# An attention and lookup-table feed-forward layer on eight cores: index words moved to other turns, halved stack copies, ramp subtractions from GpSimd to VectorE, a lead of 11 turns

## Chip, cores and metric

One Trainium2 chip, all eight cores, each with two of the sixteen batches and the same weights; no core talks to another. The metric is the device time in microseconds of the slowest core.

## The reference

```python
x = x + xattn(layernorm(x), ctx, mask, mask, Wq, bq, Wk, bk, Wv, bv)   # x, ctx: (16, 256, 512)
x = x + ffn(layernorm(x), lut, gate_idx, up_idx, down_idx)
# xattn, 16 heads of 16 rows each, over 512 positions:
dot = einsum('bhdt,bhds->bhts', q, k) / sqrt(16)
mask = target_mask[:, :, :, None] * source_mask[:, :, None, :]
dot = mask * dot - (1 - mask) * 1e6
out = einsum('bhts,bhds->bhdt', softmax(dot) * mask, v)
# ffn: every weight is one of 16 table entries
w(idx) = lut[idx];  h = silu(x @ w(gate).T) * (x @ w(up).T);  out = h @ w(down).T
```

## The kernel before

Two jobs run side by side for the first 197 us of the profiled execution, then the feed-forward layer runs alone.

The attention goes through 2 batches of 32 turns; a turn is one piece of 128 keys by 512 queries for two heads. In a turn TensorE computes the scores (`ps_t`), ScalarE the exponential (`probs`), and in every other turn TensorE multiplies the exponentials of four heads with the values (`values`, into `ps_o`), after the scores of the next piece. The softmax needs a maximum for each query beforehand: the same scores are computed a first time the other way round (a "step", in `ps_s`, a ring of two places), VectorE takes the maxima (`maxima`, L905), and eight steps (a quarter of a batch) make one `max` entry, which VectorE splits and ScalarE's queue sends by DMA into the rows of `qs` (`max_rows`, L453). Steps lead the turns by LEAD = 12; `FIRST_STEPS` says which turns of the ramp hold one step and which two.

The lookup job decodes the weights. GpSimd's queue loads indices (`load_indices`, L573, three buffers); ScalarE makes words of them (`make_words`, L432, 33 of 512 columns); SP's queue spreads each pair of words over partitions (`spread_words`, L415, four DMAs, two buffers); VectorE makes one-hot bits (`hot`, L916, two instructions for a group k), TensorE looks up (`look_up`, L1172, 16 matrix products, mostly one look per turn) and ScalarE stores the weights (L766). `words_turn(k)` gives the turn in which ScalarE makes words k; GpSimd issues load k + 3 in the same turn, behind those words. `make_words` for an even k waits until the spread of two groups before has landed, because it overwrites its source. ScalarE's order in a turn is: exponential, `max_rows` if any, weights of the look, preparations, words.

q, k and v are projected by TensorE, biased and masked by VectorE (`take_rows`, L874). q and k are cut in a high and a low part: ScalarE rounds (`raise_part`), VectorE masks the bits (`cut_high`, L860), and a subtraction gives the rest (`cut_low`, L438). In the prologue TensorE stacks the parts with selection matrices (`stack_pairs`, L1195 to L1197, two pairs of heads) and ScalarE copies the stacks to `qs` and `ks` (`take_stack`, L733). The second halves of q and k in the ramp are subtracted by GpSimd and stacked by SP's DMAs, together with mask rows that GpSimd's queue spreads (`spread_mask`, L422). GpSimd also multiplies the values with the mask (`mask_values`, L585), and in each half batch sends the inverse sums through DRAM (`send_inverse`, `spread_inverse`, `store_rows`, L625 to L653), after which SP loads the rows for the feed-forward layer (`load_group`, L512).

Every engine works strictly in its own order; TensorE's is written in `FIRST` for the prologue and in `entries_of`, `looks_at` and `body` for the turns:

```python
if not early: fill(made[0])                      # a step of a later turn
if m % 8 == 0: values(previous); wait(max_in)    # quarter end
wait(exp_done, m); pair_scores(ps_t, ...)        # scores of turn m
look_up(looks[0]); fill(made[1])
if pp == 0 and j > 0: values(g - 1)              # even turns
```

## Time and profile before

| what | us |
|---|---|
| median of three runs | 293.19 |
| the three runs | 292.35, 293.19, 305.33 |
| the profiled execution | 292.06 |
| its span on the slowest core, from first to last instruction | 290.3 |
| spans of the eight cores | 286.7 to 290.3 |
| TensorE busy | 272.9 (94%) |
| VectorE, ScalarE, GpSimd busy | 197.6, 146.7, 77.7 |

The profile is that of one execution, on the slowest core. TensorE's matrix products are pipelined and their ends are modelled, so a start after a start is the safer reading. The run of 305.33 was a disturbed one. All times below are microseconds from the start of the span.

### The profile page before, as it was taken

To read this page: it belongs to the slowest core of one execution; us is meant where nothing else is said; L and a number is where in the kernel's file an instruction comes from. 1 tells how busy PE (TensorE), PEld (TensorE's weight loads), DVE (VectorE), ACT (ScalarE), POOL (GpSimd) and SP (SyncE) were. 2 spreads that over 40 slices of the span, in tenths; PEclk is the share of its full clock that TensorE was granted. 3 is DMA by queue.
4 is the path that set the end of the run, shared out by engine and by line. 5 is a ranking of instruction groups with operands and counts; after the bars stand their busy time and mean duration, and the time that the engine had idled before them with its cause. 6 is when DMAs were issued, how large, how long until landed. Compare 5 with 4: busy or idle time off the path is not lost.

```text
span 290.3 us, 6153 instructions; the slowest of 8 cores (286.7 to 290.3 us)
## 1 busy us (share of the span) xinstructions
PE 272.9 (94%) x2448; PEld 141.8 (49%) x2448; DVE 197.6 (68%) x331; ACT 146.7 (51%) x221; POOL 77.7 (27%) x114
## 2 busy tenths in 40 slices
PE   8999769889899999999999997999899999999995
PEld 2456423233245333333333332446788656888764
DVE  6689898988976977998989975830564551444311
ACT  1373556656766768787787887686111020111100
POOL 7490570041331315473131610131240000000000
PEclk9999989999999999999999999999999999999999
DMA  6938699934399456789876686221113010000001
GB/s 140 251 83 271 209 244 318 300 105 173 110 272 273 136 181 208 178 264 289 239 215 202 225 268 208 67 67 50 47 36 111 0 37 37 0 3 2 0 36 37
DMA packets 23132, 42.75 MB, mean 147 GB/s; under 512 B 4716, under 2 KB 6964, under 8 KB 23104
## 3 DMA queue, kind: packets, MB, share of 16 engines
q1 hardware_dynamic: 16384, 27.73, 29.4%
q0 software_dynamic: 5024, 13.69, 18.0%
q10 hardware_dynamic: 1696, 0.94, 1.2%
q8 instruction: 19, 0.31, 0.5%
q14 instruction: 9, 0.07, 0.1%
HBM read 16.84 MB, written 2.51 MB: 67 GB/s over the span
## 4 chain that ended last, share of the span: by engine, by line
PE 63%; DVE 11%; DMA 9%; issue 8%; SPq 3%; ACT 2%; POOL 2%; ACTq 1%; DVEq 0%; POOLq 0%
PE ps_j L1172 10%; PE ps_u L1332 9%; PE ps_d L1349 9%; PE ps_g L1332 9%; PE ps_s L1180 6%; PE ps_o L1241 5%; DVE mx L905 4%; DVE onehot L916 3%; PE ps_t L1180 3%; PE ps_o L1250 3%; DMA spread<-words 3%; PE ps_s L1155 3%; DMA den_rows<-rden 2%; SPq L415 2%; DMA rows<-den_rows 1%
## 5 line engine op out<-in xcount | busy, mean ns | idle before, releaser
L905 DVE TENSOR_REDUCE mx<-ps_s 128x2 f32<-128x1024 f32 x64 | 76.7, 1219 | 5.7 <-PE ps_s L1180 5.3
L759 ACT ACTIVATE probs<-ps_t 128x1024 f32<-128x1024 f32 x64 | 65.5, 1023 | 27.5 <-PE ps_t L1180 27.2
L1172 PE MATMUL ps_j<-onehot,diag 128*32 128x512 fp8e4 (+1 forms) x1008 | 66.4, 384 | 5.4 <-DVE onehot L916 4.1
L916 DVE TENSOR_SCALAR onehot<-spread,bits 128x1024 uint32<-128x1024 uint32 (+1 forms) x66 | 48.6, 774 | 4.6 <-DMA spread<-words 3.0
L766 ACT ACTIVATE w<-ps_j 128x512 f16<-128x512 f32 (+1 forms) x63 | 37.6, 597 | 7.0 <-PE ps_j L1172 6.1
L1172 PEld LDWEIGHTS ps_j<-onehot,diag 128*32 128x32 f16 x1008 | 21.4, 96 | 39.3 <-issue 16.6
L810 ACT ACTIVATE sil<-ps_g,scales 128x256 f32<-128x256 f32 (+1 forms) x22 | 10.4, 473 | 49.3 <-PE ps_g L1332 46.2
L1241 PE MATMUL ps_o<-probs,vt 128*17 128x512 f32 x256 | 34.2, 609 | 0.1
L1180 PE MATMUL ps_s<-ks,qs 64*128 64x512 f32 x128 | 31.2, 487 | 2.4 <-DVE mx L905 2.1
L1332 PE MATMUL ps_u<-xt,w 128*128 128x256 f16 (+1 forms) x264 | 32.4, 273 | 1.0 <-DVE hf L1113 1.0
L1332 PE MATMUL ps_g<-xt,w 128*128 128x256 f16 (+1 forms) x264 | 32.4, 273 | 0.0
L573 POOL DMA_DIRECT2D idx_sb<-idx x33 | 21.4, 649 | 40.9 <-ACT words L432 40.9
L1180 PE MATMUL ps_t<-qs,ks 64*128 64x512 f32 x128 | 28.5, 442 | 3.1 <-DMA qs<-mt 1.9
L1180 PEld LDWEIGHTS ps_s<-ks,qs 64*128 64x128 f32 x128 | 11.9, 183 | 33.9 <-issue 18.5
L1332 PEld LDWEIGHTS ps_u<-xt,w 128*128 128x128 f16 (+1 forms) x264 | 26.0, 100 | 4.8 <-DVE hf L1113 1.3
L1332 PEld LDWEIGHTS ps_g<-xt,w 128*128 128x128 f16 (+1 forms) x264 | 26.0, 100 | 3.2 <-issue 0.2
L1113 DVE SCALAR_TENSOR_TENSOR hf<-sil,scales,ps_u 128x256 f32<-128x256 f32 (+1 forms) x22 | 10.5, 479 | 25.0 <-PE ps_u L1332 25.0
L1349 PE MATMUL ps_d<-w,ht 128*128 128x512 f16 (+3 forms) x132 | 25.5, 352 | 0.0
L1180 PEld LDWEIGHTS ps_t<-qs,ks 64*128 64x128 f32 x128 | 12.0, 184 | 20.5 <-issue 10.0
L432 ACT ACTIVATE words<-idx_sb 128x512 uint16<-128x512 int32 (+1 forms) x33 | 20.3, 621 | 2.8 <-DMA idx_sb<-idx 2.8
L1349 PEld LDWEIGHTS ps_d<-w,ht 128*128 128x128 f16 (+1 forms) x132 | 12.9, 98 | 11.6
L1129 DVE SCALAR_TENSOR_TENSOR res<-ps_d,scales,xg 128x512 f32<-128x512 f32 (+1 forms) x4 | 2.7, 682 | 15.9 <-PE ps_d L1349 15.9
(145 smaller groups left out, 234.7 us busy)
## 6 DMA issues: line engine op xcount, KB each, us to landing
spread<-words SPq DMA_DIRECT2D x64, 256.0 KB, 4.6
idx_sb<-idx POOLq DMA_DIRECT2D x32, 256.0 KB, 4.7
ks<-kp SPq DMA_DIRECT2D x12, 128.0 KB, 3.2
qs<-qp SPq DMA_DIRECT2D x12, 128.0 KB, 3.9
xn<-x SPq DMA_DIRECT2D x2, 512.0 KB, 4.1
cm<-ctx SPq DMA_DIRECT2D x2, 512.0 KB, 9.0
num<-o_sb SPq DMA_DIRECT2D x32, 32.0 KB
rows<-x POOLq DMA_DIRECT2D x4, 256.0 KB, 3.7
```

Of the source, the lines that this page charges most:

```text
L432: eng.activation(words[:, j % 2, at:at + n], idx_sb[:, k % IDXS, 0:n], ACT.Exp, scale=LN2).then_inc(words_rdy, 1)
L573: pool.dma_start(idx_sb[:, k % IDXS, 0:group_width(k)], idx[:, k * GROUP:k * GROUP + group_width(k)]).then_inc(idx_in[k % IDXS], 16)
L759: act.activation(probs[:, g % 2, 2 * pp:2 * pp + 2, :], ps_t[:], ACT.Exp, scale=0.25).then_inc(exp_done, 1)
L766: act.activation(w[:, part, k * GROUP:k * GROUP + group_width(k)], look_place(n)[:, 0:group_width(k)], ACT.Copy).then_inc(look_out, 1)
L905: dve.tensor_reduce(mx[:, s % 2, col:16:8], place_of(("step", b, n)), X, ALU.max).then_inc(ring_out, 1)
L916: ins = dve.tensor_scalar(onehot[:, k % 2, t, :, 0:n], half, (3, 1)[t], bits16[:].bitcast(U32), (ALU.logical_shift_left, ALU.logical_shift ...
L1113: dve.scalar_tensor_tensor(out=hf[0:w, i % 2, :], in0=sil[0:w, i % 2, :], scalar=scales[0:w, 1:2], in1=ps_u[0:w, i % 2, 0:GT], op0=ALU.mul ...
L1172: ins = pe.matmul(look_place(n)[Q * g:Q * g + Q, 0:wide], diag[:, part, e, :], ones[:, e // 2:2 * wide:2], start=e == 0, stop=e == LQ - 1)
L1180: ins = pe.matmul(ps[:, hp, :], left[rows, half, pair, at:at + P].bitcast(F32R), right[rows, half, pair, :].bitcast(F32R), start=True, sto ...
L1241: ins = pe.matmul(ps_o[32 * i:32 * i + DW, :], vt[:, par, half, j, h0 + i, :], probs[:, g % 2, i, :], start=(j == 0), stop=(j == 3))
L1332: ins = pe.matmul(ps[0:wide, i % 2, 0:GT], w[:, wp, c:c + wide], xt[:, par, part, k, :], start=first, stop=end)
L1349: ins = pe.matmul(down_place(t, cols), ht[0:wide, i, part, t * P:(t + 1) * P], w[0:wide, wp, c + cols.start:c + cols.stop], start=(i == 0 ...
```

## The change

- `words_turn`: of four words in eight turns, before in turns 4n and 4n + 1; now in turns 2, 4, 6 and 7 of eight (turns 2, 4 and 6 have values, 7 is ahead of a quarter's end). In the ramp words 6 move from turn 4 to 2, words 7 from 5 to 4.
- First stacks: ScalarE copies each of the first two stacks pair by pair; steps 0 to 3 wait for the first pair of both, step 4 for all. The mask's transposition stands before the stacks, and the tables' first seven instructions on VectorE stand before q's rows.
- Ramp: the two subtractions of q's and k's second halves go from GpSimd to VectorE, that of q into turn 0; GpSimd's second `mask_values` goes from before turn 0 to turn 5.
- LEAD = 11: turn 12 of the first batch holds one step instead of two, every later step comes a turn later, and so do the `max` entries from the third on.
- GpSimd issues loads 3 to 5 before its ten mask DMAs; SP issues the second batch's context in turn 3 instead of before the ramp's stacks; ScalarE makes the lookup diagonals before words 3.

```diff
-LEAD = 12
+LEAD = 11
-FIRST_STEPS = (... (21,), (22,), (23, 24))
+FIRST_STEPS = (... (21,), (22,), (23,))
-MAX_TURNS = ((6, 13, 20, 28), (4, 12, 20))
+MAX_TURNS = ((6, 13, 21, 29), (5, 13, 21))
-    return ([("q", 0, 0), ("k", 0, 0), ("qs", 0, 0), ("ks", 0, 0), ("mask", 0, 0)] + steps
+    return ([("q", 0, 0), ("k", 0, 0), ("mask", 0, 0), ("qs", 0, 0), ("ks", 0, 0)] + steps
 def words_turn(k):
-    return spread_turn(k // 2) - 2 + k % 2
+    j = k // 2
+    return spread_turn(j) - (4, 2 if j % 2 else 3)[k % 2] if j > 2 else k % 2
...
# SP
             load_rows(1)
-            load_context(1, 1)
             stack(0, 2, 0)
+                    if turn == 3 and not last:
+                        load_context(1, 1)
...
# GpSimd
             for k in range(IDXS):
                 load_indices(k)
+            for k in range(IDXS, 2 * IDXS):
+                load_indices(k)
...
-            for k in range(IDXS, FIRST_GROUPS):
-                load_indices(k)
-            for k in range(FIRST_GROUPS, FIRST_GROUPS + IDXS - 1):
-                load_indices(k)
             mask_values(0, 0, 0)
...
             load_indices(FIRST_GROUPS + IDXS - 1)
-            for cuts, name in enumerate("kq"):
-                cut_low(pool, (name, 0, 1), 2 + cuts)
-            mask_values(0, 0, 1)
+                    if b == 0 and turn == 5:
+                        mask_values(0, 0, 1)
...
# ScalarE
                 name, _, s = e
+                out = {"ks": ks, "qs": qs}[name]
+                if s == 0:
+                    act.wait_ge(half_stacked, 1 + (name == "ks"))
+                    act.activation(out[:, 0, 0, :].bitcast(F32R), place_of(e)[:, 0, :], ACT.Copy).then_inc(half_taken, 1)
                 filled(act, e)
-                act.activation({"ks": ks, "qs": qs}[name][:, s // 2, 2 * (s % 2):2 * (s % 2) + 2, :].bitcast(F32R),
-                               place_of(e), ACT.Copy).then_inc(ring_act, 1)
+                first = int(s == 0)
+                act.activation(out[:, s // 2, 2 * (s % 2) + first:2 * (s % 2) + 2, :].bitcast(F32R),
+                               place_of(e)[:, first:2, :], ACT.Copy).then_inc(ring_act, 1)
...
# VectorE
             mask_high()
+            table_scale()
+            table_picked()
             dve.wait_ge(bias_in, 16)
             take_rows(0, 0, 0, "q")
...
             cut_low(dve, ("q", 0, 0), 0)
+            full(("mask", 0, 0))
+            dve.tensor_copy(mcol...)
             cut_high(("k", 0, 0), 1)
             cut_low(dve, ("k", 0, 0), 1)
-            table_scale()
-            table_picked()
-            take_rows(0, 0, 1, "k")
             table_parts()
             table_diagonals()
-            full(("mask", 0, 0))
-            dve.tensor_copy(mcol...)
+            take_rows(0, 0, 1, "k")
...
+            take_rows(0, 0, 1, "q")
             cut_high(("k", 0, 1), 2)
-            take_rows(0, 0, 1, "q")
-            cut_high(("q", 0, 1), 3)
+            cut_low(dve, ("k", 0, 1), 2)
...
+                    if m == 0 and not last:
+                        cut_high(("q", 0, 1), 3)
+                        cut_low(dve, ("q", 0, 1), 3)
...
# TensorE
+                    if s == 0 and pair == 0:
+                        ins.then_inc(half_stacked, 1)
...
+                    elif (b, n) == (0, 0):
+                        pe.wait_ge(half_taken, 2)
+                    elif b == 0 and n in (4, QTURNS):
                         drained(pe, ("ks", b, s))
                         drained(pe, ("qs", b, s))
```

VectorE at the start of the turns, before (`o_sb` and `rows` are the second halves of k and q, `onehot` the bits of look-ups 0 and 1, `mx` the maxima):

```order
L916 TENSOR_SCALAR onehot<-spread,bits 128x1024 x2
L860 TENSOR_SCALAR o_sb<-o_sb 128x512
L874 SCALAR_TENSOR_TENSOR rows<-ps_o,b_sb,mb 128x512
L860 TENSOR_SCALAR rows<-rows 128x512
L905 TENSOR_REDUCE mx<-ps_s 128x2
L916 TENSOR_SCALAR onehot<-spread,bits 128x1024 x2
L905 TENSOR_REDUCE mx<-ps_s 128x2 x2
```

And now:

```order
L922 TENSOR_SCALAR onehot<-spread,bits 128x1024 x2
L880 SCALAR_TENSOR_TENSOR rows<-ps_o,b_sb,mb 128x512
L866 TENSOR_SCALAR o_sb<-o_sb 128x512
L441 TENSOR_TENSOR o_sb<-o_sb 128x512
L911 TENSOR_REDUCE mx<-ps_s 128x2
L922 TENSOR_SCALAR onehot<-spread,bits 128x1024
L866 TENSOR_SCALAR rows<-rows 128x512
L441 TENSOR_TENSOR rows<-rows 128x512
L922 TENSOR_SCALAR onehot<-spread,bits 128x1024
L911 TENSOR_REDUCE mx<-ps_s 128x2 x2
```

The two rows of L441 are GpSimd's former subtractions; the cut of q stands behind a maximum and a one-hot of group 1 instead of ahead of them.

ScalarE at the start of the second batch, turns 32 to 35, before (`probs` is a turn's exponential, `w` the weights of a look, `words` the index words):

```order
L714 ACTIVATE o_sb<-ps_o 128x512
L759 ACTIVATE probs<-ps_t 128x1024
L766 ACTIVATE w<-ps_j 128x512
L432 ACTIVATE words<-idx_sb 128x512
L759 ACTIVATE probs<-ps_t 128x1024
L766 ACTIVATE w<-ps_j 128x512
L432 ACTIVATE words<-idx_sb 128x512
L759 ACTIVATE probs<-ps_t 128x1024
L766 ACTIVATE w<-ps_j 128x512
L759 ACTIVATE probs<-ps_t 128x1024
L766 ACTIVATE w<-ps_j 128x512
```

And now, turns 32 to 36:

```order
L715 ACTIVATE o_sb<-ps_o 128x512
L765 ACTIVATE probs<-ps_t 128x1024
L772 ACTIVATE w<-ps_j 128x512
L765 ACTIVATE probs<-ps_t 128x1024
L772 ACTIVATE w<-ps_j 128x512
L765 ACTIVATE probs<-ps_t 128x1024
L772 ACTIVATE w<-ps_j 128x512
L435 ACTIVATE words<-idx_sb 128x512
L765 ACTIVATE probs<-ps_t 128x1024
L772 ACTIVATE w<-ps_j 128x512
L765 ACTIVATE probs<-ps_t 128x1024
L772 ACTIVATE w<-ps_j 128x512
```

The words of turns 32 and 33 are gone from there; the next ones stand in turn 34, which has values.

GpSimd's queue in the second batch, from behind the mask rows of turn 0 to turn 17, before (`idx_sb` index loads, `den_rows` and `rows` the inverse sums and the rows they scale, `xmid` the rows stored for the feed-forward layer):

```order
L573 DMA idx_sb<-idx 128x512 x6
L625 DMA den_rows<-rden 64x64
L632 DMA rows<-x 128x512
L639 DMA rows<-den_rows 128x1x512
L573 DMA idx_sb<-idx 128x512
L648 TENSOR_TENSOR rows<-num,rows 128x512
L650 TENSOR_TENSOR rows<-rows 128x512
L653 DMA xmid<-rows 128x512
L573 DMA idx_sb<-idx 128x512 x2
```

And now:

```order
L577 DMA idx_sb<-idx 128x512 x4
L624 DMA den_rows<-rden 64x64
L631 DMA rows<-x 128x512
L577 DMA idx_sb<-idx 128x512
L638 DMA rows<-den_rows 128x1x512
L577 DMA idx_sb<-idx 128x512
L647 TENSOR_TENSOR rows<-num,rows 128x512
L649 TENSOR_TENSOR rows<-rows 128x512
L652 DMA xmid<-rows 128x512
L577 DMA idx_sb<-idx 128x512
```

Two of the six index loads now stand ahead of the mask rows, and the last of the four waits for the words of turn 7, where the last of the six waited for those of turn 9.

## Rows read from the trace of the kernel before

**Rows 1.** Two stretches (busy time of each engine, granted clock, DMAs), core 4:
```profile
core 4: us, PE busy (x) PEld busy (x) DVE busy (x) ACT busy (x) POOL busy (x), PEclk, DMA share, GB/s
...
41.00:44.50 3.50, 3.50 (x26) 0.88 (x26) 3.43 (x4) 0.60 (x1) 1.07 (x2) 0.52 0.96 297
...
179.00:186.00 7.00, 4.78 (x66) 1.86 (x66) 6.83 (x13) 4.46 (x8) 0.55 (x1) 1.00 0.20 72
```

**Rows 2.** Order of time, prologue, VectorE (start us, us, engine, line; idle in brackets):
```profile
11.63 0.75 DVE L874 SCALAR_TENSOR_TENSOR rows<-ps_s,b_sb,mb 128x512 f32<-128x512 f32 x1 [0.30 <-PE ps_s L1155]
...
13.13 0.43 DVE L860 TENSOR_SCALAR rows<-rows 128x512 uint32<-128x512 uint32 x1
...
14.14 0.68 DVE L438 TENSOR_TENSOR q<-rows 128x512 fp32r<-128x512 f32 x1
...
15.99 0.17 DVE L936 TENSOR_SCALAR lut_b<-lut_b 128x16 f32<-128x16 f32 x1
...
17.40 0.75 DVE L874 SCALAR_TENSOR_TENSOR o_sb<-ps_t,b_sb,mb 128x512 f32<-128x512 f32 x1
...
19.79 9.14 DVE L905 TENSOR_REDUCE mx<-ps_s 128x2 f32<-128x1024 f32 x8
```

**Rows 3.** Order of time, ramp, turns 0 to 3, three engines:
```profile
34.97 2.53 DVE L860 TENSOR_SCALAR rows<-rows 128x512 uint32<-128x512 uint32 x1 [0.76 <-ACT rows L705]
...
35.90 1.30 POOL L438 TENSOR_TENSOR o_sb<-o_sb 128x512 f32<-128x512 f32 x1
...
38.55 2.29 DVE L916 TENSOR_SCALAR onehot<-spread,bits 128x1024 uint32<-128x1024 uint32 x2
...
38.81 1.48 POOL L585 TENSOR_TENSOR vt<-vt,mcol 128x512 f32<-128x512 f32 x1
...
40.99 1.90 PE L1172 MATMUL ps_j<-onehot,diag 128*32 128x512 fp8e4 x16 [1.81 <-DVE onehot L916]
...
43.03 1.40 DVE L916 TENSOR_SCALAR onehot<-spread,bits 128x1024 uint32<-128x1024 uint32 x2
...
44.48 0.50 PE L1180 MATMUL ps_t<-qs,ks 64*128 64x512 f32 x2
```

**Rows 4.** DMAs: index load 6, all loads of 0:45, all spreads (KB, us to landing):
```profile
DMA to landing us min/median/max: 10.1/10.1/10.1
...
idx_sb<-idx POOLq DMA_DIRECT2D x9, 256.0 KB, 6.4
...
spread<-words SPq DMA_DIRECT2D x64, 256.0 KB, 4.6
```

**Rows 5.** Order of time, TensorE, three places where it waited:
```profile
58.54 0.50 PE L1180 MATMUL ps_t<-qs,ks 64*128 64x512 f32 x2 [1.43 <-DMA qs<-mt]
...
76.30 0.50 PE L1180 MATMUL ps_s<-ks,qs 64*128 64x512 f32 x2 [1.05 <-DVE mx L905]
...
181.33 1.05 PE L1172 MATMUL ps_j<-onehot,diag 128*32 128x512 fp8e4 x16 [1.77 <-DVE onehot L916]
```

**Rows 6.** Order of time, TensorE, scores of turns 33 to 36:
```profile
127.72 0.46 PE L1180 MATMUL ps_t<-qs,ks 64*128 64x512 f32 x2
...
129.61 0.50 PE L1180 MATMUL ps_t<-qs,ks 64*128 64x512 f32 x2
...
132.27 0.40 PE L1180 MATMUL ps_t<-qs,ks 64*128 64x512 f32 x2
...
133.91 0.40 PE L1180 MATMUL ps_t<-qs,ks 64*128 64x512 f32 x2
```

**Rows 7.** Chain that ended last, second batch (start us, us, what):
```profile
148.89 0.54 POOL idx_sb L573
...
149.81 6.48 DMA den_rows<-rden
...
164.82 2.46 DMA xmid<-rows
...
169.97 8.13 DMA spread<-words
```

21 lines of the change are left out of this document (11 added, 10 removed).

## The prediction

> **What bounds the kernel now.** I read the table of stretches first. TensorE works in nearly every stretch, so the whole is bound by TensorE except where it stands still, and a change of order is worth only those places. Two stretches stand out: 41 to 44.5 us (busy throughout, but the granted clock is 0.52: the lower level, 1.2 GHz) and 179 to 186 us (4.78 of 7.0 us busy) [rows 1]. Next I read the order of time in the prologue and ahead of 41 us, then what TensorE waited for longest, then where the scores of one turn start after those of the turn before, and last the chain of waits behind the gap at 180 us.
>
> In the prologue the chain is VectorE's: take q's rows at 11.63, cut, subtract; TensorE stacks, ScalarE copies the stacks, step 0 follows, and from 19.79 eight maxima of 1.14 us each (9.14 / 8) without a gap [rows 2]. In the ramp, VectorE's cut of q's rows took 2.53 us from 34.97 and the one-hots from 38.55 took 2.29 us for two, where the next two took 1.40; GpSimd ran its subtraction (1.30) and its product of values and mask (1.48) beside them [rows 3]. TensorE's look-up of turn 2 waited 1.81 us for that one-hot, began at 40.99 and ran at the lower clock; the scores of turn 3 start only at 44.48 [rows 1, 3]. Later TensorE waits 1.43 us for the maxima's DMA (turn 8), 1.05 us for a maximum (turn 14) and 1.77 us for a one-hot at 181.33 [rows 5]. In between it is short of fractions only: of two turns without values, the one whose index words ScalarE makes lasts 1.89 us (127.72 to 129.61), the one without words 1.64 (132.27 to 133.91) [rows 6].
>
> **The change part by part.** All sums are made against the profiled execution, 292.06 us, whose span of 290.3 leaves 1.8 us around it; the undisturbed runs of before lie at 292.35 and 293.19, and the latter is the median, 1.1 above it.
>
> *Prologue.* Seven table instructions move ahead of q's rows. They took from 15.99 to 17.40, 1.41 us; 0.3 us of that falls into an idle piece in front of 11.63, so q's chain starts 1.1 us later [rows 2]. Against this, stacks are copied in halves: step 0 waits for two half copies instead of two whole ones, and the mask's transposition and copy leave the place between the stacks and step 0. I take half of the delay as regained: 0.5 us lost. The ends are 1.1 lost (no cover at all) and 0.3 gained (both whole copies shortened by half, so step 0 waits for TensorE alone). Nothing hides it, since the eight maxima start behind step 0. GpSimd's ten mask DMAs now stand behind three index loads that wait for words; they have until the mask spreads at 33 us, and I count nothing; landing later they would hold those spreads, and turn 6's step behind them, one for one.
>
> *Ramp, turns 0 to 2.* VectorE now does, behind the first pair of one-hots (end 33.2, now 33.7): q's rows 0.67, cut and subtraction of k 0.33 + 0.68, maximum 1.14, one-hot 0.65, cut and subtraction of q 0.33 + 0.68, one-hot 0.65 (from start to start; 0.68 is the same subtraction's price on VectorE in the prologue, and a free cut took 0.43 there [rows 2]; a free pair of one-hots took 1.40 [rows 3]). The sum is 5.1, so the second one-hot is ready at 38.9 instead of 40.9. The two subtractions cost VectorE 1.4 us and give back 2.1 (2.53 less 0.43) and 0.8 (2.29 against 1.40). TensorE's look-up of turn 2 then starts at about 39 with a gap of 0.3 us. With that gap I expect the granted clock to stay at its upper level, so the look-up and the values behind it cost about 1.0 us each instead of the 3.5 us together from 40.99 to 44.48; if it falls all the same, 1.5 of this is lost. Scores of turn 3: about 40.9, a gain of 3.6 net of the prologue.
>
> *Ramp, turn 2 to 5.* Here part is given back. Index words 6 move from turn 4 to turn 2, between two exponentials of ScalarE. ScalarE gets there at about 41.0. Their load is still issued behind the mask spreads, at about 35.9. In the trace that load took 10.1 us to land, beside a median of 6.4 for nine index loads in this stretch [rows 4]; the loads of the context and its mask, which lay on the same DMA engines, now come only in turn 3, on SP's queue between a spread and the stacks for turn 12, which have eight turns to spare. I take 6.4, so it lands at 42.3, ScalarE stands 1.3 us, and the exponential of turn 3 and the scores of turn 4 are late by 1.0. VectorE is then just behind as well: it has four maxima in turns 3 and 4, which would have cost TensorE 0.5 us and now lie inside that wait. Left at turn 5 and at turn 8: 2.5 us. The wait for the maxima's DMA before turn 8 stays, since that DMA is issued behind the scores of turn 7 in both kernels. The ends for the whole ramp are 1.0 lost (load as slow as before, see the first rival) and 4.1 gained.
>
> The Trainium skill, SBUF — State Buffer, section "Who interferes with whom", says that VectorE and GpSimd share a pair of ports, that whichever instruction takes it first keeps it for its whole length, and that a VectorE subtraction with both inputs in SBUF counts against a GpSimd instruction that reads SBUF. The trace agrees with it in the two places of [rows 3]. It also speaks against the change: GpSimd's second product of values and mask is only moved, to turn 5, where it meets other one-hots. By that rule it would cost up to its 1.48 us again; I put it at nothing.
>
> Without that page the row says the same: the product at 38.81 cost the one-hots 0.9 us [rows 3]. In turn 5 VectorE has about as much time left before TensorE asks for the next one-hot, so I count 0, with 0.9 as the other end.
>
> *Lead 11.* One step leaves turn 12 and one comes into turn 20 of the second batch. VectorE has one maximum less (1.14 us) before turn 14, where TensorE waited 1.05 for it [rows 5]; TensorE saves the step's 0.4 there and pays 0.35 at the end. Gain 1.1, ends 0.3 and 1.5.
>
> *Words beside values.* A turn without values that held words lasted 0.25 us longer (1.89 against 1.64) [rows 6]. Of eight turns two are like that, so 0.5 us in eight turns and 2.5 from turn 14 to 55; in the first batch projections cover part of it: 2.0. A turn with values lasts 1.0 us more (129.61 to 132.27 is 2.66, against 1.64), four times what the words cost, so I count them as covered there; if they were not, the 0.25 would come back. Ends 0.7 and 2.8.
>
> *Tail.* In the second batch GpSimd sat on an index load (148.89) before it could send the inverses at 149.81; that DMA, with two index loads and a spread around it, took 6.48 us, and from there the chain runs to the middle rows' store (164.82 + 2.46), the spread held behind it on SP's queue (last piece 169.97 + 8.13) and the one-hot [rows 7], for which TensorE stood 1.77 us [rows 5]. Now those loads are issued two turns earlier, so the inverses leave at about 148.0 and should land in some 4.5 us. The spread gains about 4 us, more than the 1.77 it has to. What is late next is ScalarE's exponential at 1.6 us a turn. I count 1.8 for the wait, 0.5 for turns 24 and 25 without words, and 0.35 against for the added step: 2.0, ends 0.5 and 3.0.
>
> Sum: 2.5 + 1.1 + 2.0 + 2.0 = 7.6, so 292.06 - 7.6 = 284.5 for an execution like the profiled one, and with the median lying a little above it 285.2.
>
> **The rivals.** First, the early words: if load 6 takes its 10.1 us again, it lands at 46.0, 3.7 later than I take, and ScalarE, which can't run the next exponential past it, holds TensorE for all of that. Time 285.2 + 3.6 = 288.8. For it speaks the only measurement of this very load [rows 4]; against it, the context's loads have gone.
>
> Second, the moves don't do what they say: words beside values meet other waits, or the spread before the tail stays late because as many bytes are in flight. Then 0.7 and 0.5 remain of 2.0 and 2.0: 288.0. For it speaks that TensorE's printed waits in the middle are small.
>
> Third, better: load 6 lands in time and the words give their upper end: 282.8.
>
> Fourth, slower: words 2j now stand four turns behind the spread of j - 2, which must have landed before they overwrite its source; until now it was six. Four turns are some 9 us, a spread is issued over 3 us and lands behind its last piece, leaving an estimated 2 us in the tightest group. The median landing was 4.6 [rows 4], but the piece issued at 169.97 took 8.13 [rows 7]. If landings were like that one throughout, the eleven later groups would wait on ScalarE by some 1.5 us each (8.1 - 4.6 - 2), and the time would be 285.2 + 16.5 = 301.7; it turns slower than before from 0.7 us each (7.6 / 11), by over 2% from 1.2. Of seventeen spreads I found one that slow.
>
> **How the numbers follow.** Forecast 0.45, with a range of its own of 283 to 287.5; first rival 0.20; second 0.18; third 0.12; fourth 0.05. Two per cent of 293.19, about what a measurement of this kernel can tell from no change, is 5.9 us, so faster means under 287.3. The forecast is under it in six cases of seven, the third case always, the first two in one of four: 0.39 + 0.12 + 0.09 = 0.60. Slower by over 2%: the fourth, 0.05. Within: 0.35. The range of eight in ten runs from 281.8, 1 us under the third case, to 290.8, 2 us over the first rival.
>
> **What would show it.** Right: VectorE's cut of q's rows in the ramp at 0.4 us, the look-up of turn 2 at about 39.5 with the granted clock at 1.0 after it, turn 3's scores at about 41; in the second batch turns 33 and 34 at 1.65 and 2.6; no wait on a one-hot near 180, feed-forward starting near 190 instead of 197.2. Wrong: step 0 later than 20.4; ScalarE idle before words 6 for over 3 us; ScalarE waiting for spreads before words in later turns; a TensorE stretch under full clock in the ramp.

## The result, and the profile after

The changed kernel takes 294.81 us (median of 7 runs) where the kernel before takes 293.19: a ratio of 1.0083, 95% interval 1.0042 to 1.0123. It is slower by 0.8%, inside the 2% band, and above the forecast's range. The ratio compares undisturbed runs alone (five of the seven, median 294.77), so it is not the quotient of the two medians. The execution that was profiled took 295.12 us. The time is that of the slowest core, and its cores are (span, mean granted clock):

```profile
core 0: 287.7 us, clock 0.988
core 1: 289.9 us, clock 0.992
core 2: 287.7 us, clock 0.994
core 3: 290.5 us, clock 0.988
core 4: 288.7 us, clock 0.988
core 5: 293.3 us, clock 0.983
core 6: 288.2 us, clock 0.993
core 7: 290.8 us, clock 0.987
```

The core shown ahead of the prediction, core 4, became 1.6 us shorter (290.3 to 288.7); another one is now the slowest, and seven of the eight lost clock. So the two kernels are compared by stretch and on all cores. The table gives the time from the start of one turn's scores to the start of another's. "Sum" is what the forecast's terms come to in that stretch (gain positive).

| stretch | sum | core 4, before to after | gain | median of 8 cores, before to after | gain |
|---|---|---|---|---|---|
| start to turn 0 | -0.5 | 32.84 to 33.13 | -0.3 | 32.81 to 33.73 | -0.9 |
| turns 0 to 3 | +4.1 | 11.64 to 7.63 | +4.0 | 10.97 to 7.61 | +3.4 |
| turns 3 to 7 | -1.1 | 9.83 to 11.36 | -1.5 | 10.39 to 11.37 | -1.0 |
| turns 7 to 10 | 0 | 10.25 to 13.93 | **-3.7** | 10.14 to 13.66 | **-3.5** |
| turns 10 to 16 | +1.1 | 19.27 to 18.25 | +1.0 | 19.27 to 18.27 | +1.0 |
| turns 28 to 34 | 0 | 14.50 to 15.95 | **-1.4** | 14.64 to 16.02 | **-1.4** |
| turns 16 to 28 and 34 to 56 | +2.0 | 80.72 to 79.49 | +1.2 | 80.71 to 79.11 | +1.6 |
| turns 56 to 63 | +2.0 | 17.72 to 15.53 | +2.2 | 15.52 to 15.52 | **0** |
| sum | +7.6 | | +1.5 | | -0.8 |

On core 4 the gains that were forecast are there, near their size but for that of the words (1.2 of 2.0). Two stretches that were priced at nothing take 5.1 us back. Core 5, the slowest now, loses 5.0 us in turns 7 to 10 (10.01 to 14.98) and 3.8 in turns 28 to 34 (14.67 to 18.49).

The ramp first, in order of time on core 4 (VectorE's cut of q's rows and its subtraction, then TensorE's look-up of turn 2 and the scores of turn 3), answering [rows 3]:

```profile
36.95 0.43 DVE L866 TENSOR_SCALAR rows<-rows 128x512 uint32<-128x512 uint32 x1
37.42 0.69 DVE L441 TENSOR_TENSOR rows<-rows 128x512 f32<-128x512 f32 x1
...
38.92 1.05 PE L1181 MATMUL ps_j<-onehot,diag 128*32 128x512 fp8e4 x16 [0.40 <-DVE onehot L922]
...
40.76 0.50 PE L1189 MATMUL ps_t<-qs,ks 64*128 64x512 f32 x2
```

The cut takes 0.43 us instead of 2.53, the wait for the one-hot is 0.40 instead of 1.81, the look-up runs at 1.05 instead of 1.90 (granted clock 1.00 from 40 to 44 us, where it was 0.52 [rows 1]), and turn 3 starts 3.7 us earlier. Then the scores of turn 8, and turns 29 to 32, TensorE on core 4:

```profile
57.84 0.80 PE L1189 MATMUL ps_t<-qs,ks 64*128 64x512 f32 x2 [2.93 <-DMA qs<-mt]
58.57 1.90 PE L1181 MATMUL ps_j<-onehot,diag 128*32 128x512 fp8e4 x16
...
119.58 0.28 PE L1234 MATMUL ps_s<-ident,mx 128*16 128x128 f32 x1
121.20 0.50 PE L1189 MATMUL ps_s<-ks,qs 64*128 64x512 f32 x2 [1.34 <-DVE mx L911]
...
127.63 0.50 PE L1189 MATMUL ps_t<-qs,ks 64*128 64x512 f32 x2 [0.81 <-DMA qs<-mt]
```

The wait for the maxima's DMA at turn 8 is 2.93 us, not 1.43 [rows 5]; over the eight cores it is 2.93 to 3.97 where it was 1.20 to 1.92. The first instructions behind it are long (0.80, 1.90): the granted clock is 0.50 from 57.8 to 62 us. The step of turn 30 waits 1.33 to 1.34 us on all eight cores, which none did before. At turn 32 core 5 waits 1.97 us for the same DMA, and the granted clock is 0.53 from 130.8 to 134.4 us:

```profile
130.87 0.79 PE L1189 MATMUL ps_t<-qs,ks 64*128 64x512 f32 x2 [1.97 <-DMA qs<-mt]
131.59 1.90 PE L1181 MATMUL ps_j<-onehot,diag 128*32 128x512 fp8e4 x16
```

The page, that of core 5, says it in one group, TensorE's scores, whose idle time in front is 8.5 us, 6.4 of it ended by that DMA (3.1 and 1.9 on the page before, that of core 4), and its clock row has a 5 behind turn 8 and an 8 behind turn 32 among the nines:

```profile
PEclk9999999959999999998999999999999999999999
...
L1189 PE MATMUL ps_t<-qs,ks 64*128 64x512 f32 x128 | 28.8, 447 | 8.5 <-DMA qs<-mt 6.4
```

Why the transfer lands late shows in the table of stretches, core 4, after (columns as in [rows 1]; the last two are the DMA engines' busy share and GB/s):

```profile
32.00:36.00 4.00, 2.77 (x25) 1.09 (x25) 3.97 (x6) 2.75 (x4) 3.03 (x6) 1.00 0.50 161
40.00:44.00 4.00, 3.85 (x38) 1.21 (x32) 4.00 (x5) 3.13 (x5) 0.55 (x1) 1.00 1.00 330
...
52.00:56.00 4.00, 2.91 (x30) 0.74 (x28) 3.85 (x8) 2.15 (x3) 1.95 (x2) 1.00 1.05 299
56.00:58.00 2.00, 0.16 (x2) 0.16 (x2) 1.44 (x4) 0.60 (x1) 1.72 (x4) 0.74 0.93 318
58.00:60.00 2.00, 2.00 (x18) 0.59 (x18) 0.00 (x0) 1.02 (x1) 0.26 (x1) 0.50 0.54 201
```

and before, core 4:

```profile
32.00:36.00 4.00, 2.43 (x24) 0.87 (x22) 3.24 (x5) 2.72 (x4) 3.00 (x7) 1.00 0.46 150
...
56.00:60.00 4.00, 2.57 (x30) 0.71 (x28) 3.43 (x7) 2.01 (x3) 1.44 (x3) 1.00 0.46 174
```

From 40 us on the DMA engines have no gap in either kernel (0.95 to 1.05 in every stretch of 4 us up to 56). Before, the maxima's DMA is issued at 54.76, as this stretch ends; after, at 52.57, in the middle of it. The context and its mask, 0.75 MB that used to go out at 33 us where the engines were half busy, now go out at 43.7 into the full stretch.

### The profile page after: what moved, and what is told of

It reads as the page before. It is cut to its first block, busy times and chain, and to the rows that moved or that the text cites. A ratio compares the mean times of both kernels' runs of the same rounds, so it can differ in the third digit from the quotient of the medians.

```text
span 293.3 us, 6157 instructions; the slowest of 8 cores (287.7 to 293.3 us)
## 1 busy us (share of the span) xinstructions
PE 272.1 (93%) x2448; PEld 142.3 (48%) x2448; DVE 197.6 (67%) x333; ACT 150.1 (51%) x223; POOL 74.2 (25%) x112
## 4 chain that ended last, share of the span: by engine, by line
PE 64%; DVE 11%; DMA 9%; issue 8%; SPq 2%; ACTq 2%; ACT 2%; POOL 1%; DVEq 0%
PE ps_j L1181 13%; PE ps_u L1345 9%; PE ps_d L1362 9%; PE ps_g L1345 8%; PE ps_s L1189 7%; PE ps_o L1254 5%; DMA qs<-mt 5%; PE ps_t L1189 4%; DVE mx L911 3%; DVE onehot L922 3%; DMA idx_sb<-idx 2%; PE ps_s L1164 2%; DMA lut_b<-lut 2%; PE ps_s L1159 1%; PE ps_g L1362 1%
## 5 line engine op out<-in xcount | busy, mean ns | idle before, releaser
L1181 PE MATMUL ps_j<-onehot,diag 128*32 128x512 fp8e4 (+1 forms) x1008 | 68.1, 392 | 2.0 <-DVE onehot L922 1.7
L922 DVE TENSOR_SCALAR onehot<-spread,bits 128x1024 uint32<-128x1024 uint32 (+1 forms) x66 | 50.5, 801 | 1.8 <-PE ps_s L1181 0.8
L577 POOL DMA_DIRECT2D idx_sb<-idx x33 | 20.1, 610 | 65.2 <-ACT words L435 64.5
L1254 PE MATMUL ps_o<-probs,vt 128*17 128x512 f32 x256 | 33.2, 594 | 0.1
```

The costliest lines, as they stand in the source:

```text
L577: pool.dma_start(idx_sb[:, k % IDXS, 0:group_width(k)], idx[:, k * GROUP:k * GROUP + group_width(k)]).then_inc(idx_in[k % IDXS], 16)
L922: ins = dve.tensor_scalar(onehot[:, k % 2, t, :, 0:n], half, (3, 1)[t], bits16[:].bitcast(U32), (ALU.logical_shift_left, ALU.logical_shift ...
L1181: ins = pe.matmul(look_place(n)[Q * g:Q * g + Q, 0:wide], diag[:, part, e, :], ones[:, e // 2:2 * wide:2], start=e == 0, stop=e == LQ - 1)
L1254: ins = pe.matmul(ps_o[32 * i:32 * i + DW, :], vt[:, par, half, j, h0 + i, :], probs[:, g % 2, i, :], start=(j == 0), stop=(j == 3))
```

## The experiments

Sixteen kernels, all timed against the kernel before on their own chip. The stretches are medians over eight cores of the profiled execution, worked out as in the table above; "wait" is that of turn 8's scores.

| kernel | ratio, 95% interval | turns 3 to 7 | wait | turns 8 to 16 | 28 to 34 |
|---|---|---|---|---|---|
| before | 1 | 10.39 | 1.34 | 25.29 | 14.64 |
| changed | 1.0083, 1.0042 to 1.0123 | 11.37 | 3.25 | 26.04 | 16.02 |
| ctx_early | 1.0073, 1.0047 to 1.0100 | 16.82 | 1.17 | 24.28 | 15.99 |
| lead_12 | 1.0029, 1.0003 to 1.0056 | 11.37 | 2.89 | 26.42 | 14.40 |
| ramp_words_old | 1.0004, 0.9980 to 1.0029 | 11.37 | 3.10 | 25.70 | 16.11 |
| before_ctx_late | 1.0097, 1.0063 to 1.0132 | 9.86 | 3.12 | 26.35 | 14.60 |
| ctx_early_lead_12_words_old | 0.9977, 0.9938 to 1.0017 | 12.22 | 1.73 | 25.85 | 14.40 |
| lead_12_words_old | 1.0000, 0.9982 to 1.0018 | 11.36 | 2.79 | 26.37 | 14.41 |
| subtractions_alone | 1.0001, 0.9979 to 1.0022 | 11.37 | 2.54 | 26.43 | 14.60 |
| ctx_cut | 0.9949, 0.9916 to 0.9981 | 11.37 | 1.89 | 24.28 | 16.16 |
| ctx_behind_turn_8_lead_12 | 0.9932, 0.9909 to 0.9954 | 11.37 | 1.25 | 26.36 | 14.39 |
| **ctx_behind_turn_8_words_old** | **0.9886, 0.9846 to 0.9925** | 11.37 | 0.43 | 26.18 | 14.48 |
| matmuls_in_wait | 1.0049, 1.0009 to 1.0089 | 11.37 | 0.67 | 24.28 | 15.64 |
| ctx_behind_turn_8_filled | 1.0046, 1.0022 to 1.0071 | 11.37 | 0 | 26.89 | 14.41 |
| jobs_10_11 | 1.0085, 1.0059 to 1.0112 | 11.37 | 0.39 | 29.52 | 14.39 |
| all_words_old | 0.9905, 0.9887 to 0.9924 | | | | |
| gpsimd_subtracts | 1.0018, 0.9978 to 1.0057 | 10.53 | 1.27 | 26.12 | 14.41 |
| before_ctx_behind_turn_8 | 1.0160, 1.0102 to 1.0218 | 10.53 | 1.21 | 29.61 | 14.69 |

**Where the context load stands.** `ctx_early` undoes its move in the changed kernel; `before_ctx_late` makes that move alone in the kernel before, with the signs of this diff turned:

```diff
             load_rows(1)
+            load_context(1, 1)
             stack(0, 2, 0)
...
-                    if turn == 3 and not last:
-                        load_context(1, 1)
```

`ctx_cut` leaves most of the second batch's context out:

```diff
-                sp.dma_start(cm[:], ctx[bass.ds(b, 1), :, :].rearrange("o (p t) f -> p (o t) f", p=P)
+                few = P if b == 0 else 4
+                sp.dma_start(cm[0:few], ctx[bass.ds(b, 1), :, :].rearrange("o (p t) f -> p (o t) f", p=P)[0:few]
```

In what was expected, "backlog theory" and "volume theory" are names for one claim: the DMA engines are busy without a gap up to turn 8, so the transfer that stands last there is late by the bytes ahead of it.

> The changed kernel with one part undone: the second batch's context and mask load stands ahead of the ramp stacks again, as before (it no longer goes out in turn 3). Backlog theory: in the changed kernel the 16 DMA engines are busy without a gap from 40 us to past 56 us, and the maxima's transfer for turn 8 lands when that backlog ends; the 0.75 MB moved into it cost 0.75 MB / 315 GB/s = 2.4 us there. So the scores of turn 8 wait 0.5 to 1.9 us on every core instead of 2.9 to 4.0, the granted clock stays at 1.00 behind them, turn 10 starts 2 to 4 us earlier than in the changed kernel (on core 4 near 62.5 instead of 66.05), and the time is 290 to 292 us, ratio to the kernel before 0.99 to 1.00. Rival (words): it is the index loads of words 6 to 9, up to 2 us earlier, that stand beside the maxima's issue; then the wait stays at 2.9 to 4.0, the clock falls as in the changed kernel, and the ratio stays near 1.008. Either way the 1.3 us that the step of turn 30 waits for DVE's maxima stays.

> The kernel before with one part of the change done alone: the second batch's context and mask load goes out in turn 3 instead of ahead of the ramp stacks. Backlog theory: the load leaves a stretch in which the DMA engines are under half busy (32 to 36 us, 0.46) and joins one without a gap (40 to 57 us), so the maxima's transfer for turn 8 lands 1.5 to 2.5 us later, the scores of turn 8 wait 2.5 to 4 us instead of 1.2 to 1.9, and where the wait passes 2.9 us the granted clock falls for some us behind it: slower by 1.5 to 5 us, ratio 1.005 to 1.017. Rival (words, or the ramp being 3 us earlier is what matters): the wait stays below 2 us and the ratio within 0.997 to 1.003.

> The changed kernel with the second batch's context cut to 4 of its 128 partitions (0.016 MB instead of 0.5 MB, issued at the same place and time; the second batch is computed from stale context). It leaves out bytes and moves nothing. Volume theory: 0.48 MB / 315 GB/s = 1.5 us less stands ahead of the maxima's transfer, so the scores of turn 8 wait 1.2 to 2.5 us instead of 2.9 to 4.0 and the clock falls on few cores: turn 10 is 1.5 to 4 us earlier, ratio 0.996 to 1.002. Rival (the transfer is late for another reason: its issue beside GpSimd's, or the spread in front of it): wait and clock as in the changed kernel, ratio 1.005 to 1.010.

In `ctx_early` the wait at turn 8 fell to 0.99 to 1.31 us and turns 8 to 10 took 6.01 to 6.03 on every core, as the backlog theory said; yet the time stayed (1.0073), which the rival had for another reason. ScalarE's words 6, then TensorE, core 4:

```profile
48.01 0.63 ACT L435 ACTIVATE words<-idx_sb 128x512 uint16<-128x512 int32 x1 [6.72 <-DMA idx_sb<-idx]
...
49.61 0.79 PE L1188 MATMUL ps_t<-qs,ks 64*128 64x512 f32 x2 [6.02 <-ACT probs L764]
50.76 1.90 PE L1180 MATMUL ps_j<-onehot,diag 128*32 128x512 fp8e4 x16
```

Words 6 now stand in turn 2 and wait 6.72 us for their index load (issued at 36.4), and the exponential of turn 3 stands behind them: turns 3 to 7 take 14.8 to 18.7 us. The same bytes at another place make another transfer the late one. In `before_ctx_late`, where nothing else is changed, the move alone costs 1.0%: the wait grows to 1.33 to 4.09 us, and on six cores turns 8 to 10 take 7.06 to 7.98 us instead of 6.02. And with 0.48 MB left out and nothing moved, `ctx_cut` is 1.3% faster than the changed kernel, a little more than forecast (the clock falls on three cores still); TensorE, core 4:

```profile
57.43 0.49 PE L1190 MATMUL ps_t<-qs,ks 64*128 64x512 f32 x2 [1.55 <-DMA qs<-mt]
57.86 1.05 PE L1182 MATMUL ps_j<-onehot,diag 128*32 128x512 fp8e4 x16
```

So it is what the load brings (its bytes, or the packets that were cut with them), not the order of two issues, that made the maxima late. In the chain of waits on core 4 the maxima's DMA takes 3.17 us in the kernel before, 5.83 in `before_ctx_late`, 4.67 in the changed kernel and 3.29 in `ctx_cut`.

**The lead and the early words.** The edit of `lead_12`:

```diff
-LEAD = 11
+LEAD = 12
-FIRST_STEPS = ((8,), (9,), (10,), (11, 12), (13, 14), (15,), (16,), (17,), (18, 19), (20,), (21,), (22,), (23,))
+FIRST_STEPS = ((8,), (9,), (10,), (11, 12), (13, 14), (15,), (16,), (17,), (18, 19), (20,), (21,), (22,), (23, 24))
-MAX_TURNS = ((6, 13, 21, 29), (5, 13, 21))
+MAX_TURNS = ((6, 13, 20, 28), (4, 12, 20))
```

and of `ramp_words_old`, in `words_turn`:

```diff
     j = k // 2
+    if 6 <= k < 10:
+        return spread_turn(j) - 2 + k % 2
```

`lead_12_words_old` has both, `ctx_early_lead_12_words_old` the early context as well.

> The changed kernel with one part undone: the steps lead by 12 turns again, with the old first steps and the old turns of the quarter maxima. Theory (the odd turn): at a lead of 11 the turned maxima of a quarter stand in an odd turn, 29, without values, so that the next step finds VectorE still at the maxima (1.33 to 1.34 us on all 8 cores) and the DMA goes out in turn 30, 2.6 us later than before; at 12 both go, turns 28 to 33 take 12.6 us again instead of 14.2, and the scores of turn 32 wait under 0.5 us. The turn 8 wait of 2.9 to 4.0 us and the clock after it stay, since the first entry, turn 6, is the same in both tables. Time 292.5 to 294 us, ratio 1.000 to 1.005. Rival (spreads): turn 32 waits because words 20 and 21 are made side by side in turns 30 and 31 and their two spreads are issued back to back in front of the maxima's transfer; then turn 32 still waits 0.4 to 2 us at a lead of 12.

> The changed kernel with one part undone: words 6 to 9 are made in turns 4, 5, 8, 9 as before, not in 2, 4, 6, 7; all later words stay as changed. Rival (words): index loads 11 and 12 no longer go out at 52.0 and 55.6 us, the issue of the maxima's transfer takes 1.1 us instead of 1.6, and the scores of turn 8 wait 1.2 to 2.0 us with the clock at 1.00 after them: 290 to 292 us. Backlog theory: the two loads are 0.5 MB of some 5 MB between 40 and 58 us, so the wait shrinks by at most 0.5 / 0.315 = 1.6 us while spread 3 and its one-hots come later; the wait stays at 1.5 us or more, or turns 4 to 7 lose what it gains: 292 to 295 us.

> The changed kernel with two parts undone: words 6 to 9 in turns 4, 5, 8, 9 and a lead of 12 with its old tables; the context load stays in turn 3. Volume theory: as the run with old ramp words alone (scores of turn 8 wait 1.8 to 4.1 us, clock falls behind most of them), with the 1.6 us of turns 28 to 33 given back: ratio 0.993 to 0.998. If the two parts have nothing to do with each other the sum of the single runs says 1.0004 - (1.0083 - 1.0029) = 0.995.

> The changed kernel with three parts undone: the second batch's context load ahead of the ramp stacks, words 6 to 9 in turns 4, 5, 8, 9, a lead of 12 with its old tables. Volume theory: from 36 us to the scores of turn 8 the DMA engines are without a gap, so whichever transfer stands last there is late: with the context late it is the maxima's (2.9 to 4.0 us at turn 8), with the context early and words 6 in turn 2 it is index load 6 (3.9 to 6.7 us on ScalarE, turns 3 to 7 in 15 to 19 us). With words 6 needed two turns later and the context in the emptier 34 to 37 us, neither is last: turn 3 at 40.3 to 42, turns 3 to 7 in 11 to 12 us, a wait of 1 to 2 us at turn 8, clock 1.00 after it, turn 10 near 62 to 63 (64.6 in the kernel before), turns 28 to 33 as before; ratio 0.988 to 0.994. Rival (what comes early waits later): the 3 us of the ramp are bytes that aren't there yet, the sum of the waits in turns 3 to 8 grows by 2 to 3 us whatever the order, and the ratio is 0.997 to 1.003.

At a lead of 12 turns 28 to 34 take 14.4 us on every core, no step waits there, and turn 32's scores wait on none: the odd turn is the cause, not the spreads of words 20 and 21, which are as in the changed kernel. The turned maxima stand ahead of the values again (TensorE, core 4):

```profile
120.95 0.27 PE L1234 MATMUL ps_s<-ident,mx 128*16 128x128 f32 x1
121.15 1.05 PE L1254 MATMUL ps_o<-probs,vt 128*17 128x512 f32 x8
```

But what lead 11 gives elsewhere goes with it, so the whole is worth 0.5% at most, with intervals that touch; with old ramp words there is no difference at all (1.0004, 1.0000), where adding the two single effects had said 0.995 and the forecast 0.993 to 0.998. From turn 10 to 56 the median core takes 113.55 us changed and 113.82 at lead 12, 113.68 and 113.88 with old ramp words: over all these turns the lead is worth 0.3 us or less. `ramp_words_old` left the wait at turn 8 (1.81 to 4.12 us); it is 0.8% faster than the changed kernel, with intervals apart, and the stretches of its one profile do not show where. It has the same 11.37 us for turns 3 to 7, so early words were not what made them longer than before. With the context early, the words old and a lead of 12 the forecast of 0.988 to 0.994 was missed as well (0.9977): the wait at turn 8 is 0 to 2.93 us, and on three cores turns 3 to 7 still take 13.6 to 16.0, for a reason that stays open.

**The ramp's subtractions, alone and in place.** `subtractions_alone` makes this edit in the kernel before; `gpsimd_subtracts` takes the same out of `ctx_behind_turn_8_words_old`.

```diff
-            cut_high(("k", 0, 1), 2)
             take_rows(0, 0, 1, "q")
-            cut_high(("q", 0, 1), 3)
+            cut_high(("k", 0, 1), 2)
+            cut_low(dve, ("k", 0, 1), 2)
...
+                    if m == 0 and not last:
+                        cut_high(("q", 0, 1), 3)
+                        cut_low(dve, ("q", 0, 1), 3)
...
-            for cuts, name in enumerate("kq"):
-                cut_low(pool, (name, 0, 1), 2 + cuts)
-            mask_values(0, 0, 1)
...
+                    if b == 0 and turn == 5:
+                        mask_values(0, 0, 1)
```

> The kernel before with one part of the change done alone: the two subtractions of the ramp and their order on VectorE, the second mask product of GpSimd in turn 5; tables, words, prologue, context as before. Volume theory: turn 3 starts near 41 to 42 instead of 42.3 to 44.5, words 6 wait for nothing (they are in turn 4), the context is early, and turn 8 waits 1.2 to 2.5 us for the maxima's DMA: 1 to 3 us of gain are kept at turn 10, ratio 0.990 to 0.997. Rival (what comes early waits later): the wait at turn 8 takes it all, ratio 0.998 to 1.002. VectorE against GpSimd in turn 5 (one-hots 1.2 to 1.3 us beside the product instead of 0.7) costs up to 1 us in either.

> The run with the context behind turn 8 and old ramp words, with the ramp's subtractions back on GpSimd in their old order. Alone on the kernel before, the subtractions on VectorE changed nothing (1.0001). Volume theory: they were worth the 3 us of the ramp all the time, and it was the transfers at turn 8 that took them; without 0.75 MB in the way they are seen: here turn 3 starts at 43 to 44.5 again, turn 8 near 57.5 to 58.5, ratio 0.994 to 1.000 (0.9886 plus 1.5 to 3.5 us). Rival: the ramp's length never matters, the transfers set turn 8 anyway; ratio 0.987 to 0.991.

Alone they bring turn 3 from a median of 44.05 to 40.62 and leave the time where it was (1.0001): turns 3 to 7 take 1.0 more, the wait at turn 8 rises to 1.44 to 3.50 us, and the clock behind it costs the rest. That was the rival. Taken out of the best kernel below, where the bytes are out of the way, the same edit costs 1.3% (1.0018 against 0.9886, a little above its forecast): turn 8 starts at a median of 58.83 instead of 55.71. So it was a real gain all along, and the transfers took it.

**The clock behind the wait.** `matmuls_in_wait` fills TensorE's wait in the changed kernel, `ctx_behind_turn_8_filled` in `ctx_behind_turn_8_lead_12`:

```diff
+MORE = 20
...
                         if b * 4 + s == 0:
                             pe.wait_ge(max0_in, 32)
+                        if (b, m) == (0, QTURNS):
+                            pe.wait_ge(exp_done, QTURNS)
+                            for _ in range(MORE):
+                                pe.matmul(ps_t[:, 0, 0:2 * P], diag[:, 0, :, :].rearrange("p t c -> p (t c)"),
+                                          diag[:].rearrange("p o t c -> p (o t c)"), start=True, stop=True)
                         wait(pe, max_in, (b * 4 + s) * 32)
```

> The changed kernel with 20 small matmuls (256 columns each, about 0.11 us, 2.2 us in all; their result is overwritten) in TensorE's wait ahead of the scores of turn 8. They compute nothing; DMA and words stay as changed. Clock theory: of the 2.2 to 3 us that turns 8 to 10 take longer than before on most cores (7.1 to 8.2 us instead of 6.0), all is the granted clock of 0.50 to 0.81 behind the idle wait; with the wait filled the clock stays at 1.00 and turns 8 to 10 take 6.0 to 6.3 us on most cores, while the scores of turn 8 start when they did (within 0.3 us of 57.7 to 59.9): 1.1 to 2 us of gain, ratio 1.001 to 1.005. Rival: the clock follows something else (the wait isn't its cause), then turns 8 to 10 take 7 to 8 us still and the ratio is 1.007 to 1.010.

> The run with the context behind turn 8 and a lead of 12, with the 20 small matmuls in the wait besides. The wait there should be 1.0 to 2.4 us, so up to 1.2 us of the 2.2 us of matmuls come out behind the landing on some cores, against 1.2 to 2 us of clock on the cores that fall: ratio within 0.003 of its twin without them; if its clock falls on 3 or more of 8 cores without them, 0.001 to 0.004 below.

TensorE, core 4, with the filler:

```profile
55.04 2.36 PE L1317 MATMUL ps_t<-diag 128*128 128x256 f16 x20
58.04 0.50 PE L1190 MATMUL ps_t<-qs,ks 64*128 64x512 f32 x2 [0.64 <-DMA qs<-mt]
58.47 1.05 PE L1182 MATMUL ps_j<-onehot,diag 128*32 128x512 fp8e4 x16
```

The DMA still lands near 58 us; what is gone is the slow stretch. On seven of eight cores turns 8 to 10 take 6.01 to 6.03 us, as before, instead of 7.07 to 8.41. So in this profile 1.1 to 2.4 us of the 3.5 lost in turns 7 to 10 was the clock, and the rest the landing. In the time the gain is not clear of noise (1.0049 against 1.0083, intervals that overlap), though the forecast for it was met. The filler has a price elsewhere too: TensorE's first wait in the feed-forward layer, for VectorE's `hf` (L1123), is 1.57 to 2.10 us instead of 0.91 to 0.97 on all cores, and on core 1 the clock falls behind it (granted 0.57 from 204 to 208 us); TensorE, core 1 of `matmuls_in_wait`:

```profile
204.03 2.74 PE L1351 MATMUL ps_u<-xt,w 128*128 128x256 f16 x12 [2.06 <-DVE hf L1123]
```

Why, no run here shows. On the kernel with the context behind turn 8, where the wait is short, the filler makes the kernel 1.1% slower, and its forecast (within 0.3%) was missed; the same wait grew there, to 1.52 to 2.02.

**The context behind turn 8.** On the changed kernel with the edit of `lead_12`, and that of `ramp_words_old` too in the second:

```diff
-                    if turn == 3 and not last:
+                    if turn == 8 and not last:
+                        sp.wait_ge(t_done, 9)
+                        settle(sp, settled)
                         load_context(1, 1)
-NEXT_JOBS = {9: "k", 11: "q", 15: "v", 19: "v", 23: "k", 25: "q"}
+NEXT_JOBS = {11: "k", 12: "q", 15: "v", 19: "v", 23: "k", 25: "q"}
```

`jobs_10_11` is the second of these with `{10: "k", 11: "q"` there; `before_ctx_behind_turn_8` is the kernel before with the load held back in the same way and its projections in turns 10 and 11 too; `all_words_old` is the second with the kernel before's whole `words_turn`, `return spread_turn(k // 2) - 2 + k % 2`.

> The changed kernel with a lead of 12 and its old tables, and with the second batch's context load held back until the scores of turn 8 have run, its projections moved from turns 9 and 11 to 11 and 12 so that they don't wait for it. Volume theory: this does what the cut context did without leaving anything out (0.75 MB less before turn 8, into the stretch from 58 to 64 us in which the kernel before has its DMA engines under half busy): scores of turn 8 wait 1.0 to 2.4 us, the clock falls on at most 2 cores; 0.9949 of the cut context less the 1.6 us of turns 28 to 33 gives 0.989, range 0.985 to 0.994. Rival (what comes early waits later): some other transfer is last (spread 4, the context itself at turn 11, the first gathers), and the ratio is 0.996 to 1.002.

> As the run with the context behind turn 8 and a lead of 12, and words 6 to 9 in turns 4, 5, 8, 9 besides. If index loads 11 and 12 ahead of turn 8 (0.5 MB) matter as bytes do, the scores of turn 8 wait 0.5 to 1.6 us less again (0.0 to 1.5 us), and the ratio is 0.002 to 0.005 below its twin's; if only the order matters it is the same as its twin's within 0.002, or above it, since words 8 and 9 then stand in the turns behind the quarter's end.

> The run with the context behind turn 8 and old ramp words, with the second batch's projections in turns 10 and 11 instead of 11 and 12. There a step waited 1.51 us for VectorE's maxima in turn 13, where the quarter's turned maxima stand just behind the two projections. If that collision is what turns 8 to 16 lose (25.9 to 26.4 us against 25.3 of the kernel before), they take 25.0 to 25.5 us, turn 16 starts near 81.0 and the ratio is 0.984 to 0.988. If the maxima are late for VectorE's whole load there, it comes back in another turn: ratio 0.987 to 0.991.

> The run with the context behind turn 8 and a lead of 12, with all words in their old turns, not only words 6 to 9. It takes the gain of the later words away, which was put at 2.0 us (0.7 to 2.8): turns 33 to 56 take 51.3 us as before, not 49.9 as in the changed kernel, and turns 28 to 29 the 0.6 us more; ratio 0.991 to 0.996. If the words bring nothing, it equals the twin with old ramp words alone (0.9886) within 0.002.

> The kernel before with its context load held back until the scores of turn 8 have run and the projections in turns 10 and 11; all else as before. Volume theory: its turn 8 waits 1.2 to 1.9 us for the maxima's DMA at the end of the same backlog; 0.75 MB less takes up to 1.4 us of it: turn 8 at 56.5 to 57.5, ratio 0.993 to 0.998. Rival (only the ramp decides, the wait at turn 8 is the transfer's own time): the wait stays above 1 us, ratio 0.998 to 1.003.

The first came out in its range: the wait at turn 8 is 1.16 to 1.29 us, the scores and the look-up behind it run at the full clock on every core, and turns 8 to 16 take 1.1 us more than before. The second is 0.5% below the first, in its range too, though their intervals overlap. It beats both kernels: 288.59 us, 0.9886 of before. TensorE at turn 8 and at turn 13, core 2 (one of its two slowest), no core of it below a mean clock of 0.997:

```profile
56.16 0.49 PE L1193 MATMUL ps_t<-qs,ks 64*128 64x512 f32 x2 [0.44 <-DMA qs<-mt]
56.58 1.05 PE L1185 MATMUL ps_j<-onehot,diag 128*32 128x512 fp8e4 x16
...
74.81 0.50 PE L1193 MATMUL ps_s<-ks,qs 64*128 64x512 f32 x2 [1.51 <-DVE mx L915]
```

Putting the projections one turn earlier, to be rid of that 1.51, was a miss of 2%: the context isn't in (SP's issue and TensorE's k, core 4):

```profile
57.30 0.43 SPq L471 DMA_DIRECT2D cm<-ctx  x1
...
64.68 3.75 PE L1168 MATMUL ps_s<-cm,wk_sb 128*128 128x512 f32 x4 [2.66 <-DMA cm<-ctx]
```

7.4 us after its issue k starts, and its four matmuls take 3.75 us where a free four took 1.98. The kernel before with a late context has the same collision (1.0160), and its wait at turn 8 stays at 1.13 to 1.45: there it was the transfer's own time, as the rival said, and not the backlog (in the chain of core 4 the DMA takes 2.96 us, 3.17 before). Its ratio lies outside both ranges, since turns 8 to 16 take 4.3 us more. With all words in their old turns the best kernel loses 0.2%, less than its interval: the later words are worth some 0.6 us in the time, if anything, not 2.

## Why the prediction was wrong

The mechanism of the ramp, which carried most of the sum, was right: the cut, the one-hots, the clock and turn 3 (forecast 40.9, measured 40.76) came as worked out. The forecast fell with this step: "The wait for the maxima's DMA before turn 8 stays, since that DMA is issued behind the scores of turn 7 in both kernels." The wait was 2.93 us on core 4 instead of 1.43, and with the clock behind it turns 7 to 10 cost 3.5 us (median of the cores) that the sum had at nothing.

- *The failed step.* It took the landing as a fixed time behind the issue. In the chain of waits on core 4 the piece was 3.17 us before; after, it is 4.67 there and 5.06 at turn 32 (5.71 and 6.23 on core 5):

```profile
53.13 4.67 DMA qs<-mt
...
122.52 5.06 DMA qs<-mt
```

  Turns that start some 2 us earlier (the issue is at 52.57 instead of 54.76) ask for the maxima while the DMA engines still have what the kernel before had nearly done by then, and 0.75 MB more. I had weighed the moved context only against the stacks on its own queue, "which have eight turns to spare"; the transfer that it hit is on ScalarE's queue. (The Trainium skill, DMA: Bandwidth & Descriptors, section "Issuing engines are not separate DMA queues", says that transfers issued by different engines run on the same 16 DMA engines and interleave; the traces agree: with nothing moved but the context on SP's queue, ScalarE's transfer took 5.83 us instead of 3.17.) `before_ctx_late` and `ctx_cut` show it from both sides, `gpsimd_subtracts` against `subtractions_alone` that it hid the ramp's gain.
- *The clock* was watched in the ramp and forgotten at turn 8. A gap that grew there cost 1.1 to 2.4 us more in the profile (`matmuls_in_wait`).
- *Early words.* The first rival's mechanism is real (its 3.6 us should be the 3.7 that it names): with the context early ScalarE waits 6.7 us for load 6. It did not happen here because the very move that spoiled turn 8 kept load 6 to waits of 0.75 us (core 4) and 1.64 (core 5). What I booked there, 1.1 us between turn 3 and turn 8, was lost, but mostly for another reason, so that term's size came by luck: the product on GpSimd beside the one-hots of turn 5, which I put at nothing with 0.9 as its other end. VectorE, GpSimd and TensorE, core 4:

```profile
46.80 2.52 DVE L922 TENSOR_SCALAR onehot<-spread,bits 128x1024 uint32<-128x1024 uint32 x2
...
47.05 1.05 POOL L589 TENSOR_TENSOR vt<-vt,mcol 128x512 f32<-128x512 f32 x1
...
49.47 1.05 PE L1181 MATMUL ps_j<-onehot,diag 128*32 128x512 fp8e4 x16 [0.73 <-DVE onehot L922]
```

  Two one-hots take 2.52 us where a free pair takes 1.40, 1.1 us more, and TensorE waits 0.73 us for them. (With product and subtractions both back in their old places, `gpsimd_subtracts` takes 10.53 us for turns 3 to 7 instead of 11.37; no run moves the product alone.) The sentence of the Trainium skill (SBUF — State Buffer, "Who interferes with whom"), by which the product would cost up to 1.48 again, was nearer than my zero.
- *Lead 11.* The 1.1 us at turn 14 came (1.0). Missed was that the lead shifts the turned maxima of turn 28 into turn 29, which has no values: 1.34 us of wait for VectorE and a DMA issued at 121.97 instead of 119.34, 1.4 us in all (3.8 on core 5, with the clock). Missed too was a gain of 1.0 us in later turns (next bullet).
- *Words* were mis-sized: 2.0 forecast, 0.6 measured. Turn 33 went from 1.88 to 1.75 us, not to 1.64. `lead_12`, which has the words and the old lead, keeps 0.6 of the 1.6 us of the table (80.71 to 80.14); the other 1.0 is lead 11's (turn 36 takes 2.94 us before and in `lead_12`, 2.61 in the changed kernel). In the time the words count for 0.2%.
- *Tail.* The 2.0 came, as 2.2, on the one core that had the wait. On the other seven turns 56 to 63 took 15.5 us already, and core 2's last scores started at 196.44, 0.33 us ahead of core 4's 196.77. So in this execution the term was worth 0.3 us in the time, whatever it was on the core. In others it can be worth more: each kernel that keeps the old later words has a core with a long tail (18.04 us on the slowest core of `before_ctx_late`, 16.01 and 16.27 in `subtractions_alone` and `before_ctx_behind_turn_8`), and none of the kernels with the new ones has it (15.53 at most).
- *Prologue.* The moved table also meets its own load: VectorE waited 0.46 to 2.31 us for it on six cores, which the sum had not; the 0.9 us at turn 0 is a median over cores that differ by 1.9 before and 2.9 after, and no run takes this part out by itself. On core 5:

```profile
11.37 0.17 DVE L942 TENSOR_SCALAR lut_b<-lut_b 128x16 f32<-128x16 f32 x1 [1.73 <-DMA lut_b<-lut]
```

Still open: why words early and late, lead 11 and 12 don't add up in the time (0.995 expected, 1.0000 measured). Cores of one execution differ by up to 2.8 us in the wait at turn 8 (`before_ctx_late`), and the time takes the worst of eight, which may be all there is to it; no run shows it.

## What to carry to other kernels

Where the DMA engines have no gap, as here from 40 us to turn 8, a stretch can be bounded by bytes: making an engine faster, or moving a load from a half-empty stretch into it, then only chooses which transfer is late, on whatever queue it stands. So look for the bytes that can go behind the next deadline, and move their reader with them. A gap that grows on TensorE is priced with the clock behind it, not by its length alone. And a term read on the slowest core counts only down to the next slowest one.
